# The list of steps made anew in a one-core post-LN decoder layer: VectorE and GpSimd steps at other times

### What does this kernel compute?

```python
x = _layernorm(x + attn(x, qkv_w, qkv_b, out_w, out_b))            # 16 heads of 16, rotary on q and k
x = _layernorm(x + xattn(x, ctx, ctx, WQ, bQ, WK, bK, WV, bV, WO, bO, lens))   # 16 heads of 64
x = _layernorm(x + ffn(x, router_w, w1, b1, w2, b2))               # 14 experts, 256 -> 512 -> 256, argmax

# xattn
allowed = (arange(Sk)[None, :] <= arange(Sq)[:, None]) & (arange(Sk)[None, :] < source_seq_len[:, None])
attn = softmax(where(allowed, scores, NEG))
# ffn
sel = all_out[n, argmax(logits[n])]; moe_out = sel * softmax(logits)[n, argmax]
```

### What was edited?

Only the text of STEPS differs. It holds the same 1,725 steps, each on the same engine, in another order; within most kinds (norm, max, exp, turn, pv, scores, K, V, Q) the order among themselves stays. Against each other, VectorE steps with two operands in SBUF (rot, rot_sum, keys_v, w_lo_v) and GpSimd steps (norm, w_lo_p, keys_p, bias, check) stand elsewhere. Shown are the beginning and the end of the list; the middle is rearranged in the same way.

```diff
 STEPS = """
-xT.0 w_hi.0 spread.1 w_hi.1 xT_hi.0 xT.1 spread_out.1 xT_hi.1 spread.0 w_lo_v.0 xT_lo.0 w_lo_v.1 xT_lo.1 v.0
-spread_out.0 v.1 v_out.0 qk.0 v_out.1 xT.2 qk_out.0 xT_hi.2 xT_lo.2 cT.0 rot.0 qk.1 cT_hi.0 w_hi.3 w_hi.4 cT_lo.0
-rot_sum.0 w_lo_v.3 qkT.0 qkT_out_a.0 check.3 keys_p.0 check.4 qk_out.1 cT.1 w_lo_v.4 xT.3 cT_hi.1 xT_hi.3 scores.s.0.0
-w_hi.5 cT_lo.1 xT_lo.3 K.0.0 rot.1 w_lo_p.5 w_hi.6 K.0.1 K_out_v.0.0 max.s.0.0.0 w_lo_p.6 qk.2 exp.s.0.0.0 rot_sum.1
-K_out_v.0.1 max.s.0.0.1 exp.s.0.0.1 qk_out.2 qkT.1 check.5 check.6 max.s.0.1.0 V.0.0 qkT_out_v.1 inv.s.0.0 exp.s.0.1.0
-bias.s.0 check.7 check.8 max.s.0.1.1 rot.2 K.0.2 V_out_a.0.0 w_hi.2 exp.s.0.1.1 norm.s.0.0.0 bias.s.1 norm.s.0.0.1
-check.9 turn.s.0.0.0 K.0.3 late.0 K_out_v.0.2 copy_v.s.0.0.0 rot_sum.2 keys_p.1 scores.s.1.0 K_out_a.0.3 w_lo_v.2
...
-turn.x.15.1.1 id.12 stats.x.10 bias.x.12 rstd.x.10 wo.11 warm.0 o_hi.x.15.0 o_lo.x.15.0 ln.x.10 gelu.0 copy_a.x.15.1.1
-pv.x.15.1 o_hi.x.15.1 added.x.11 rT.11 rT_out_a.11 stats.x.11 fc1.1 o_lo.x.15.1 rstd.x.11 logits.11 gelu.1 wo.12
-ln.x.11 logits_out.11 top.5 warm.1 choose.5 scale.5 count.5 gate.5 rank.5 place.5 added.x.12 hot_p.5 hot_v.5
-insert.0.4 insert.1.4 rT.12 rT_out_a.12 logits.12 stats.x.12 rstd.x.12 logits_out.12 top.6 ln.x.12 scale.6 choose.6
-scatter.10 insert.0.5 insert.1.5 fc2.0 gate.6 warm.2 scatter.11 count.6 rank.6 fc2.1 place.6 hot_v.6 scatter.12
+xT.0 xT_hi.0 check.3 check.4 w_hi.0 w_lo_v.0 xT_lo.0 w_hi.1 spread.1 spread.0 xT.1 xT_hi.1 w_lo_v.1 qk.0 spread_out.1
+xT_lo.1 spread_out.0 v.0 qk_out.0 check.5 check.6 bias.s.0 bias.s.1 v_out.0 rot.0 xT.2 cT.0 xT_hi.2 cT_hi.0 cT_lo.0
+rot_sum.0 w_hi.3 w_hi.4 xT_lo.2 qkT.0 w_lo_v.3 qk.1 qkT_out_a.0 w_lo_v.4 v.1 qk_out.1 keys_p.0 w_hi.5 v_out.1 rot.1
+xT.3 cT.1 scores.s.0.0 cT_hi.1 xT_hi.3 w_lo_p.5 cT_lo.1 w_hi.6 xT_lo.3 max.s.0.0.0 K.0.0 max.s.0.0.1 exp.s.0.0.0
+max.s.0.1.0 K_out_v.0.0 K.0.1 w_lo_p.6 exp.s.0.0.1 exp.s.0.1.0 w_hi.2 qk.2 K_out_v.0.1 rot_sum.1 inv.s.0.0 V.0.0
+qk_out.2 norm.s.0.0.0 check.7 check.8 qkT.1 V_out_a.0.0 turn.s.0.0.0 max.s.0.1.1 check.9 bias.s.2 check.10 qkT_out_v.1
+K.0.2 rot.2 K.0.3 keys_p.1 check.11 check.12 K_out_v.0.2 rot_sum.2 late.0 exp.s.0.1.1 scores.s.1.0 K_out_a.0.3
...
+rows_out.1 added.x.11 stats.x.11 rT.11 o_hi.x.15.1 rT_out_a.11 gelu.0 held.1 fc1.1 o_lo.x.15.1 rstd.x.11 logits.11
+gelu.1 wo.12 logits_out.11 top.5 scale.5 choose.5 count.5 ln.x.11 warm.1 gate.5 rank.5 place.5 added.x.12 hot_p.5
+stats.x.12 insert.0.4 insert.1.4 rT.12 rT_out_a.12 logits.12 fc2.0 rstd.x.12 logits_out.12 top.6 scatter.10 choose.6
+scale.6 count.6 gate.6 ln.x.12 insert.0.5 rank.6 warm.2 scatter.11 place.6 fc2.1 hot_v.5 scatter.12 hot_v.6 insert.1.5
 insert.0.6 insert.1.6
 """
```

More of the change, by code:

```diff
@@ L96 @@
[L96 to L144, removed]
-o_hi.s.7.1 K.2.2 copy_v.x.3.1.0 inv.x.4.0 norm.x.4.0.0 turn.x.3.1.1 K.2.3 copy_v.x.3.1.1 o_lo.s.7.1 pv.x.3.1
@@ L161 @@
-copy_a.x.5.0.1 norm.x.5.1.0 norm.x.5.1.1 bias.x.5 id.2 exp.s.10.0.0 max.s.10.1.0 logits_out.3 yT.6 o_lo.s.9.1 pv.x.5.0
-top.1 scale.1 V_out_v.5.0 yT_out_a.6 exp.s.10.0.1 move.6.0.5 turn.x.5.1.0 out.7 choose.1 V.5.1 exp.s.10.1.0
-copy_v.x.5.1.0 inv.s.10.0 added.s.7 scatter.1 norm.s.10.0.0 max.s.10.1.1 count.1 V_out_v.5.1 xT.9 xT_hi.9 turn.x.5.1.1
-copy_a.x.5.1.1 ln.x.3 scores.x.6.0 xT_lo.9 stats.s.7 norm.s.10.0.1 move.6.1.5 cT.7 move.7.0.5 turn.s.10.0.0
-max.x.6.0.0 max.x.6.0.1 qk.9 gate.1 exp.s.10.1.1 cT_hi.7 c_load.9 copy_a.s.10.0.0 o_hi.x.5.0 turn.s.10.0.1 cT_lo.7
@@ L166 @@
-v.11 rstd.s.7 id.3 inv.s.10.1 qk_out.9 o_lo.x.5.0 rank.1 norm.s.10.1.0 scores.x.6.1 place.1 rot.9 max.x.6.1.0 v_out.11
-max.x.6.1.1 ln.s.7 x_load.11 norm.s.10.1.1 copy_a.s.10.0.1 exp.x.6.0.0 exp.x.6.0.1 inv.x.6.0 pv.x.5.1 o_hi.x.5.1
-turn.s.10.1.0 copy_a.s.10.1.0 move.7.1.5 K.3.0 K_out_a.3.0 turn.s.10.1.1 exp.x.6.1.0 exp.x.6.1.1 K.3.1 norm.x.6.0.0
-o_lo.x.5.1 copy_v.s.10.1.1 rot_sum.9 norm.x.6.0.1 pv.s.10.1 K_out_v.3.1 qkT.9 turn.x.6.0.0 qkT_out_a.9 copy_a.x.6.0.0
-o_hi.s.10.1 K.3.2 turn.x.6.0.1 copy_v.x.6.0.1 keys_v.11 o_lo.s.10.1 K.3.3 K_out_a.3.2 K_out_a.3.3 inv.x.6.1 yT.7
@@ L176 @@
-Q.3.2 turn.s.11.1.0 copy_a.s.11.1.0 Q_out_a.3.2 qk.10 turn.s.11.1.1 qk_out.10 rot.10 wo.4 copy_a.s.11.1.1 mask.8
-rot_sum.10 pv.s.11.1 added.x.4 qkT.10 o_hi.s.11.1 o_lo.s.11.1 qkT_out_a.10 bias.s.8 bias.x.6 keys_p.12 stats.x.4
-rstd.x.4 rT.4 scores.x.7.0 max.x.7.0.0 rT_out_a.4 logits.4 out.8 exp.x.7.0.0 logits_out.4 max.x.7.0.1 Q.3.3 added.s.8
-ln.x.4 stats.s.8 exp.x.7.0.1 cT.8 Q_out_v.3.3 cT_hi.8 c_load.10 scores.s.12.0 cT_lo.8 V.7.0 inv.x.7.0 norm.x.7.0.0
-rstd.s.8 max.s.12.0.0 max.s.12.0.1 exp.s.12.0.0 max.s.12.1.0 ln.s.8 V_out_v.7.0 turn.x.7.0.0 x_load.12 V.7.1
@@ L196 @@
-copy_a.s.13.0.1 rstd.s.9 ln.s.9 V_out_v.8.1 yT.9 logits_out.5 top.2 scale.2 move.10.1.8 turn.s.13.1.0 qk.12 gate.2
-o_hi.x.8.1 yT_out_v.9 choose.2 Q.4.0 qk_out.12 o_lo.x.8.1 copy_a.s.13.1.0 exp.x.9.0.0 exp.x.9.0.1 turn.s.13.1.1 wo.6
-copy_a.s.13.1.1 Q_out_a.4.0 rot.12 inv.x.9.0 norm.x.9.0.0 norm.x.9.0.1 max.x.9.1.1 mask.10 exp.x.9.1.0 exp.x.9.1.1
-count.2 rank.2 pv.s.13.1 rot_sum.12 added.x.6 place.2 turn.x.9.0.0 rT.6 Q.4.1 copy_a.x.9.0.0 rT_out_v.6 inv.x.9.1
-o_hi.s.13.1 o_lo.s.13.1 turn.x.9.0.1 norm.x.9.1.0 stats.x.6 id.6 rstd.x.6 qkT.12 copy_a.x.9.0.1 scores.s.14.0
@@ L201 @@
-qkT_out_a.12 pv.x.9.0 max.s.14.0.0 Q_out_v.4.1 o_hi.x.9.0 max.s.14.0.1 turn.x.9.1.0 copy_v.x.9.1.0 move.11.0.8 out.10
-max.s.14.1.0 max.s.14.1.1 Q.4.2 bias.x.7 bias.s.10 bias.x.8 added.s.10 stats.s.10 exp.s.14.0.0 exp.s.14.0.1
-exp.s.14.1.0 norm.x.9.1.1 turn.x.9.1.1 v.15 o_lo.x.9.0 copy_v.x.9.1.1 inv.s.14.0 v_out.15 Q_out_v.4.2 scores.x.10.0
-scatter.3 rstd.s.10 norm.s.14.0.0 norm.s.14.0.1 keys_p.15 pv.x.9.1 logits.6 turn.s.14.0.0 exp.s.14.1.1 logits_out.6
-cT.10 Q.4.3 c_load.12 o_hi.x.9.1 cT_hi.10 move.11.1.8 copy_v.s.14.0.0 o_lo.x.9.1 inv.s.14.1 cT_lo.10 max.x.10.0.0
@@ L206 @@
-turn.s.14.0.1 wo.7 copy_v.s.14.0.1 ln.x.6 exp.x.10.0.0 Q_out_a.4.3 ln.s.10 added.x.7 max.x.10.0.1 norm.s.14.1.0
-turn.s.14.1.0 copy_a.s.14.1.0 yT.10 scores.x.10.1 max.x.10.1.0 yT_out_a.10 rT.7 norm.s.14.1.1 bias.s.11 bias.x.9
-exp.x.10.0.1 max.x.10.1.1 inv.x.10.0 norm.x.10.0.0 norm.x.10.0.1 turn.s.14.1.1 V.9.0 rT_out_a.7 logits.7
-copy_a.s.14.1.1 pv.s.14.1 exp.x.10.1.0 exp.x.10.1.1 stats.x.7 V_out_v.9.0 logits_out.7 move.11.0.9 turn.x.10.0.0 V.9.1
-copy_v.x.10.0.0 top.3 o_hi.s.14.1 scatter.4 rstd.x.7 turn.x.10.0.1 V_out_a.9.1 inv.x.10.1 o_lo.s.14.1 out.11
@@ L216 @@
-V_out_v.10.0 pv.x.10.1 exp.s.15.1.1 scores.x.11.0 move.12.1.9 o_hi.x.10.1 yT_out_a.11 inv.s.15.1 move.12.0.10
-scores.x.11.1 norm.s.15.1.0 max.x.11.0.0 exp.x.11.0.0 max.x.11.0.1 rank.3 turn.s.15.1.0 copy_v.s.15.1.0 place.3 K.5.3
-exp.x.11.0.1 inv.x.11.0 max.x.11.1.0 max.x.11.1.1 o_lo.x.10.1 norm.s.15.1.1 turn.s.15.1.1 V.10.1 K_out_a.5.3
-norm.x.11.0.0 scatter.6 norm.x.11.0.1 Q.5.0 copy_v.s.15.1.1 exp.x.11.1.0 exp.x.11.1.1 V_out_a.10.1 turn.x.11.0.0
-move.12.1.10 pv.s.15.1 o_hi.s.15.1 Q.5.1 inv.x.11.1 Q_out_v.5.0 mask.12 copy_v.x.11.0.0 turn.x.11.0.1 Q.5.2
@@ L221 @@
-Q_out_v.5.1 copy_v.x.11.0.1 norm.x.11.1.0 scatter.7 norm.x.11.1.1 bias.x.10 turn.x.11.1.0 o_lo.s.15.1 Q_out_a.5.2
-Q.5.3 copy_v.x.11.1.0 turn.x.11.1.1 cT.12 copy_a.x.11.1.1 Q_out_a.5.3 pv.x.11.0 o_hi.x.11.0 cT_hi.12 scores.x.12.0
-move.13.0.10 mask.13 o_lo.x.11.0 scores.x.12.1 max.x.12.0.0 max.x.12.0.1 exp.x.12.0.0 pv.x.11.1 V.11.0 o_hi.x.11.1
-move.13.1.10 exp.x.12.0.1 cT_lo.12 o_lo.x.11.1 wo.8 V_out_a.11.0 move.13.0.11 max.x.12.1.0 inv.x.12.0 max.x.12.1.1
-exp.x.12.1.0 exp.x.12.1.1 norm.x.12.0.0 norm.x.12.0.1 turn.x.12.0.0 added.x.8 out.12 copy_v.x.12.0.0 rT.8
@@ L231 @@
-turn.x.13.0.0 V.12.0 copy_v.x.13.0.0 o_lo.x.12.1 turn.x.13.0.1 exp.x.13.1.1 inv.x.13.1 V_out_a.12.0 K.6.1
-norm.x.13.1.0 norm.x.13.1.1 id.10 bias.x.11 copy_v.x.13.0.1 turn.x.13.1.0 K_out_v.6.1 wo.9 copy_a.x.13.1.0
-turn.x.13.1.1 added.x.9 stats.x.9 K.6.2 rT.9 pv.x.13.0 rT_out_v.9 logits.9 K_out_a.6.2 o_hi.x.13.0 copy_a.x.13.1.1
-move.14.1.11 move.15.0.12 held.0 held.1 scores.x.14.0 logits_out.9 o_lo.x.13.0 top.4 rstd.x.9 scores.x.14.1 scale.4
-choose.4 count.4 gate.4 pv.x.13.1 ln.x.9 rank.4 K.6.3 o_hi.x.13.1 place.4 K_out_a.6.3 V.12.1 o_lo.x.13.1 max.x.14.0.0
@@ L236 @@
-max.x.14.0.1 max.x.14.1.0 exp.x.14.0.0 exp.x.14.0.1 inv.x.14.0 wo.10 V_out_a.12.1 mask.15 added.x.10 exp.x.14.1.0
-move.15.1.12 Q.6.2 scatter.8 scatter.9 norm.x.14.0.0 seal.0 turn.x.14.0.0 copy_a.x.14.0.0 max.x.14.1.1 exp.x.14.1.1
-Q_out_v.6.2 seal_out.0 scores.x.15.0 max.x.15.0.0 rT.10 rT_out_a.10 max.x.15.0.1 Q.6.3 exp.x.15.0.0 inv.x.14.1
-Q_out_v.6.3 norm.x.14.0.1 norm.x.14.1.0 turn.x.14.0.1 logits.10 copy_v.x.14.0.1 exp.x.15.0.1 scores.x.15.1
-norm.x.14.1.1 rows.0 turn.x.14.1.0 rows_out.0 max.x.15.1.0 inv.x.15.0 copy_a.x.14.1.0 pv.x.14.0 exp.x.15.1.0
@@ new lines @@
+norm.s.0.0.1 inv.s.0.1 copy_v.s.0.0.0 qkT.2 max.s.1.0.0 norm.s.0.1.0 turn.s.0.0.1 max.s.1.0.1 qk.3 qkT_out_a.2
+exp.s.1.0.0 keys_p.2 max.s.1.1.0 copy_v.s.0.0.1 max.s.1.1.1 turn.s.0.1.0 norm.s.0.1.1 V.0.1 exp.s.1.0.1 qk_out.3
```

(33 more changed lines are left out.)

168 lines of the change are left out of this document (117 added, 51 removed).

### What did one profiled run look like?

One profiled execution on the slowest core, in us unless ns is written; L12 is line 12 of the kernel. 1 busy time (PEld: TensorE's weight loads), 2 busy tenths in 40 slices (PEclk: granted clock), 3 DMA queues, 4 the chain that ended last, 5 costly groups with the idle time before them and its releaser, 6 DMA issues.

```text
span 490.6 us, 12729 instructions
## 1 busy us (share of the span) xinstructions
PE 455.9 (93%) x4467; PEld 394.1 (80%) x4467; DVE 344.0 (70%) x967; ACT 309.1 (63%) x1407; POOL 217.6 (44%) x300
## 2 busy tenths in 40 slices
...
GB/s 169 179 177 35 67 190 127 184 218 49 68 165 28 175 24 140 229 74 172 89 152 133 74 34 178 74 158 48 31 40 79 238 373 109 210 378 372 360 37 18
DMA packets 43548, 69.32 MB, mean 141 GB/s; under 512 B 12289, under 2 KB 33782, under 8 KB 42765
## 3 DMA queue, kind: packets, MB, share of 16 engines
...
...
## 4 chain that ended last, share of the span: by engine, by line
PE 75%; DVE 8%; DMA 5%; issue 4%; POOL 3%; ACT 3%; SPq 0%; POOLq 0%; ACTq 0%; DVEq 0%
PE bank L1430 25%; PE bank L1658 8%; PE bank L1515 8%; PE bank L1853 5%; PE bank L1842 5%; PE bank L1647 5%; PE bank L1687 5%; PE bank L1474 2%; PE bank L1679 2%; PE bank L1624 2%; PE bank L1642 2%; DMA expert_rows<-y,place_i 1%; ACT probs L1105 1%; DMA vX<-v_tile 1%; DVE rot L1210 1%
## 5 line engine op out<-in xcount | busy, mean ns | idle before, releaser
L997 POOL TENSOR_TENSOR probs<-probs,row_inv 100x400 f32<-100x400 f32 x128 | 114.3, 908 | 156.2 <-DVE row_inv L1247 156.1
L1105 ACT ACTIVATE probs<-bank,neg_max 100x100 f32<-100x100 f32 x512 | 169.7, 368 | 20.3 <-DVE neg_max L1242 16.8
L1105 ACT ACTIVATION_READ_ACCUMULATOR probs<-bank,neg_max 100x1 f32 x512 | 117.8, 230 | 0.0
L1242 DVE TENSOR_REDUCE neg_max<-bank 100x4 f32<-100x400 f32 x128 | 68.8, 561 | 15.6 <-PE bank L1624 9.7
L1658 PE MATMUL bank<-ident,probs 100*100 100x100 f32 x512 | 67.0, 253 | 1.1 <-POOL probs L997 0.7
L1658 PEld LDWEIGHTS bank<-ident,probs 100*100 100x100 f32 x512 | 50.7, 129 | 11.4 <-issue 2.9
L1114 ACT COPY probsT<-bank 100x400 f32<-100x400 f32 x62 | 31.0, 501 | 34.3 <-PE bank L1658 32.4
L1515 PE MATMUL bank<-yT,W_Q 128*128 128x250 f32 (+1 forms) x224 | 49.4, 363 | 0.2 <-ACT v_tile L1084 0.2
L1254 DVE COPY probsT<-bank 100x400 f32<-100x400 f32 x66 | 37.4, 567 | 15.0 <-PE bank L1658 13.8
L1430 PE MATMUL bank<-cT_h,W_K 128*128 128x250 f32 (+1 forms) x224 | 44.6, 286 | 0.6 <-DVE cT_l L1178 0.6
L1515 PEld LDWEIGHTS bank<-yT,W_Q 128*128 128x128 f32 x224 | 38.8, 190 | 4.6 <-ACT v_tile L1084 0.5
...
## 6 DMA issues: line engine op xcount, KB each, us to landing
...
```

The lines of the kernel that those rows point to most:

```text
L997: probs_ready.mark(pool.tensor_tensor(v, v, r, ALU.mult), step)
L1105: i = act.activation(probs[:, k % SLOTS, w], sc_bank[p % 2 * 2 + u][0:T, w], ACT.Exp, bias=neg_max[:, k % SLOTS, h:h + 1], accum_out=row_s ...
L1242: max_ready.mark(dve.tensor_reduce(neg_max[:, k % SLOTS, :], src, AX_X, ALU.max, negate=True), step)
```

### What were the times without the change?

| | |
|---|---|
| median of 3 runs | 490.3 us (490.23 to 492.31) |
| the profiled execution: its own time, its span | 492.36 us, 490.6 us |
| PE busy | 455.9 us (93%) |
| DVE (VectorE) busy | 344.0 us (70%) |
| ACT (ScalarE) busy | 309.1 us (63%) |
| POOL (GpSimd) busy | 217.6 us (44%) |
| granted TensorE clock | 0.984 in the mean |
| chain that ended last | PE 75%, DVE 8%, DMA 5%, issue 4%, POOL 3%, ACT 3% |

### Faster or slower?

The edit cost 1.5% of the run time.

The kernel takes 498.6 us (median of 4 runs, 496.40 to 499.28) where the one before takes 490.6 us: a ratio of 1.015, 95% interval 1.013 to 1.018, or about 7.5 us slower. The forecast was 486 us.

A forecast was written before the change was run, and what follows sets the result against it. The prediction took TensorE to bound the kernel. It summed minus 3.5 (start), minus 1 (clock), plus 0.5 net (middle) and minus 0.5 (end) to minus 4.5 us, predicting 486.0 us, between 481.0 and 491.5 us.

The forecast's parts named there:

- these gaps: TensorE's idle time: 7.2 us from 20 to 50 us, 2.7 us from 385 to 420 us, little in steady state.
- strongest way to a slower time: Middle: TensorE waits some 0.3 us more at thirty places, 9 us against 4.5 gained, giving 495 us; slower had chance 0.14.
- 3.5 us for taking the rot products out from under the W_V splits: Start: most of TensorE's 3.90 us idle time behind the delayed rot pair and copy of K goes, minus 3.5 us.
- 1 us for the clock: Start, 20 to 50 us: granted clock was 0.89, so about 1 us may come back with the idle time.
- the two engines shutting each other out: Start: VectorE's rot pair took 4.79 us beside GpSimd's W_V splits, 0.75 us alone, read as mutual blocking.
- 1.5 us of loss there and 1 us of gain: Middle: 0 to 1 us of gain, 1.5 us of loss allowed for redrawn orders between engines; plus 0.5 us net.
- ranking the last rows before an insert: Near the end: rank.6 now precedes insert.1.5, which can bring the last scatter forward by about 0.5 us.

### Why was the prediction wrong?

**What bounds the kernel.** The prediction said that TensorE bounds it, busy 49.2 of 50 us, and that the change "can only take from these gaps, or open new ones". It opened new ones, and behind them a cost that this sentence leaves out, the lower clock. The prediction looked for the new gaps in the middle, as many small ones. The costly ones were two, near the end.

**The step that failed: what the change moves.** The prediction went through the orders of VectorE, GpSimd and TensorE and its strongest way to a slower time named buffers, bank turns and TensorE's waits; it left out that the same list orders the transfers that SyncE issues. Its sum has no term for them. This is the main cause of the 7.5 us. The new list puts the load of the first expert's weights (1 MB) ahead of a small move (the copy of a tile's V values into the buffer of their sequence), and the load of the second expert's ahead of the early reads of the sorted rows. The move then takes 6.94 us to land, and the reads 4.54 us instead of 2.93. With these two load steps alone put back, the new list takes 490.3 us instead of 498.6 (0.996 of the kernel before instead of 1.015); with these two alone moved, the old list takes 496.1 us instead of 491.3. The first load costs about 3 us and the second about 6. The Trainium skill, "DMA: Bandwidth & Descriptors", section "Queues, rings and completion order", says that SyncE's transfers share one row of rings and that on each DMA engine descriptors are consumed in ring order. The trace agrees: a move issued 0.05 us after 1 MB of weights landed 6.94 us after its issue. Whether its place in the ring did that, or the weights' traffic on the same DMA engines (busy 0.65 of the time from 360 to 365 us), was not separated: no run issued these loads at the same time from another queue. In the old list the two load steps follow `move.15.0.12` as a pair; in the new one the first stands right behind `move.13.1.11`, the second behind `gelu.0`.

**The price of a gap.** The prediction's way to 495 us counts each gap at its own length, thirty of 0.3 us as 9 us. Behind TensorE's idle 1.35 us at 368 us, the product with W_O took 4.63 us instead of 2.86, so 1.8 us more, in a stretch with a granted clock of 0.66. Behind its idle 3.10 us before 395.6 us, the next four groups of matmuls took 5.93 us; with both loads put back TensorE waited 0.33 us there and they took 3.57 us. That is 2.4 us more, at a clock of 0.50. Together the first gap cost about 3.1 us and the second 5.1 us, close to the 3 and 6 us of the runs. So each of these two gaps cost about twice what it measured.

**The gain at the start.** The prediction gave 3.5 us for taking the rot products out from under the W_V splits, and 1 us for the clock. The mechanism shows in both traces: the pair of products took 4.79 us beside the splits and 1.75 us in the new list, and TensorE's wait of 3.90 us for the copy of K behind it is gone. The prediction had the pair ahead of both splits, as the list has it; on the chip the first split started 1.2 us before the pair, which waited for its end. The new list with this start and the old order afterwards is 3.0 us faster (ratio 0.994, interval 0.991 to 0.997) against the 4.5 us of the two terms. The interval reaches from 1.3 to 4.7 us, so the sign is shown, and the size only roughly. Two things can make it smaller. The new start has waits of its own, such as 1.85 us for a rot_sum before 17.43 us (0.70 us before the change) and 1.4 us for the low part of a context tile before 24.67 us (0.56 us before the change), and TensorE's idle time from 20 to 50 us falls from 7.2 to 4.85 us only. And the microsecond for the clock is not shown: a trace of the old start has 1.00 up to 20 us and 0.94 from there to 50 us, one of the new start 0.93 and 0.99, which is the same in the mean. That run takes over the whole first part of the new list, so how much of the 3 us belongs to the exclusion alone wasn't measured.

**The rule behind it.** The prediction read the long rot pair as the two engines shutting each other out. The Trainium skill, "SBUF — State Buffer", section "SBUF: two separate sides", says that a VectorE operation with two SBUF inputs and a GpSimd operation that reads SBUF take turns on one port pair, each for the whole of its instruction. For the splits the traces agree: before, the pair ran from 23.32 us and ended after the second split, at 28 us, and in the new kernel it ended 0.6 us after the first split. The longest norm is less clear. It took 2413 ns where the median is 855, and four rot products ran beside it from 34.55 to 36 us. But the record of the norm starts 0.3 us ahead of theirs, and they were not held up, so this trace doesn't show which of the two held the ports. In the new kernel the longest norm is 1700 ns.

**The middle.** The prediction allowed 1.5 us of loss there and 1 us of gain. It lost more. With the start alone changed, a transpose near 360 us ran at 358.52 us; with the same start and the new middle it ran at 360.77, 361.03 and 363.01 us in three traces, so the new middle costs some 2 to 3 us. In the trace of the new kernel TensorE's idle time from 50 to 350 us grows from 5.2 to 7.2 us, 1.45 us of it in the stretch from 300 to 350 us, which had none before; the chain of waits there names a move of values that takes 5.64 us from 318.90 us. Which of the new orders cost it was not tried. It accounts for no net loss: with the loads put back the new list is 1.8 us faster than the one before (ratio 0.996). The parts add up roughly: 3.0 us gained at the start and 1.25 us at the end, 2 to 3 us lost in the middle and 9 us by the two loads, which is 7 to 8 us slower, as measured.

**The end.** Half a microsecond was expected from ranking the last rows before an insert. The new order of the end gave more than that. From the end of the last product with W_O to the last scatter it is 7.08 us in all three traces that have the new end, and 8.33 us in all three that have the old one: 1.25 us gained. How much of it the ranking gave was not tried. The scatter itself was issued 5.2 us later than before (421.87 against 416.66 us), since all the work ahead of it ran later.

**The other side.** The prediction's strongest way to a slower time gave 495 us through thirty small waits. The measured 498.6 us lay on that side and beyond it, but for another reason: two late transfers and the clock behind them. That the middle did lose a few microseconds was part of that guess, and it was not what made the kernel slower.
